# Eight buffers of gathered tokens, four blocks of gated results, and gather indices one per job in a routed expert layer

## The diff under test

The buffers of gathered tokens become eight (`ROWS_AHEAD`), while weights and gates keep four; the blocks of gated results become four (`YGS`), and `gated` of tile k waits for the add of tile k-4. GpSimd starts with eight fetches, and fetches tile q+8 ahead of the add of tile q. Ranking, steps and indices of tile 4+i are done in job i, whether that job is a tile or a dense block. To make room, some small tiles share memory with others that are not in use at the time (`over`, `filled`, `below_rank` in `hit`; the statistics of the last norm in `h`); the instructions on them are the same.

```diff
+ROWS_AHEAD = 8
+YGS = 4
...
-        xg = sb("xg", [P, AHEAD, KC, XROW])
+        xg = sb("xg", [P, ROWS_AHEAD, KC, XROW])
...
-        yg = early_sb[:, 0:2 * W].rearrange("p (b c d) -> p b c d", b=2, c=KC)
+        yg = early_sb[:, 0:YGS * W].rearrange("p (b c d) -> p b c d", b=YGS, c=KC)
...
             def fetch_rows(q):
 
                 pool.wait_ge(idx_done, q + 1)
-                if q >= AHEAD:
-                    pool.wait_ge(gate_done, q - AHEAD + 1)
+                if q >= ROWS_AHEAD:
+                    pool.wait_ge(gate_done, q - ROWS_AHEAD + 1)
...
-            for q in range(AHEAD):
+            for q in range(ROWS_AHEAD):
                 fetch_rows(q)
             for q in range(NQ):
-                if q + AHEAD < NQ:
-                    fetch_rows(q + AHEAD)
+                if q + ROWS_AHEAD < NQ:
+                    fetch_rows(q + ROWS_AHEAD)
                 add_rows(q)
...
-                if (q := tile_at(i)) is not None and q + AHEAD < NQ:
-                    ranks(q + AHEAD)
+                if AHEAD + i < NQ:
+                    ranks(AHEAD + i)
...
-                    if k > 1:
-                        dve.wait_ge(added, 16 * KC * (k - 1))
-                    nc.vector.tensor_tensor(yg[:, k % 2, :, :], pe_ps[:, 5, 0:W].rearrange("p (c d) -> p c d", d=D),
+                    if k >= YGS:
+                        dve.wait_ge(added, 16 * KC * (k - YGS + 1))
+                    nc.vector.tensor_tensor(yg[:, k % YGS, :, :], pe_ps[:, 5, 0:W].rearrange("p (c d) -> p c d", d=D),
...
-                q = tile_at(i)
-                further = q is not None and q + AHEAD < NQ
+                further = AHEAD + i < NQ
                 if further:
-                    steps_of(q + AHEAD)
+                    steps_of(AHEAD + i)
...
                 if further:
-                    indices(q + AHEAD)
+                    indices(AHEAD + i)
```

More of the change, by code:

```diff
@@ L936, in experts @@
         dense_gate = sb("dense_gate", [P, ND, NCH])
-        over = sb("over", [P, NE, NE])
-        filled = sb("filled", [P, NE, TOK // W])
+        over = hit[:, 2, 0:NE * NE].rearrange("p (e n) -> p e n", n=NE)
+        filled = hit[:, 1, 0:NE * (TOK // W)].rearrange("p (e n) -> p e n", n=TOK // W)
         passed = sb("passed", [P, NQ, NE])
@@ L946, in experts @@
         junk = h[:, 0:4, :].rearrange("p (b x) s -> p b (x s)", b=2)
-        below_rank = sb("below_rank", [P, KC, P])
+        below_rank = hit[:, 0, :].rearrange("p (k n) -> p k n", n=P)
         begin, grow, mine, less = (sb(n, [P, 2]) for n in ("begin", "grow", "mine", "less"))
@@ L964, in experts @@
         yt = oT[:, 0:2, :]
-        yg = early_sb[:, 0:2 * W].rearrange("p (b c d) -> p b c d", b=2, c=KC)
+        yg = early_sb[:, 0:YGS * W].rearrange("p (b c d) -> p b c d", b=YGS, c=KC)
         fin = ysh[:].rearrange("p (c d) -> p c d", d=D)
         back = x1l[:].rearrange("p (c d) -> p c d", d=D)
[L968 to L971, removed]
+        bst2 = h[:, 0, 0:6 * NCH].rearrange("p (c k) -> p c k", k=6)
+        bag2 = h[:, 0, 6 * NCH:8 * NCH].rearrange("p (c k) -> p c k", k=2)
+        nw2 = h[:, 0, 8 * NCH:12 * NCH].rearrange("p (k c) -> p k c", k=4)
+        shift2 = h[:, 0, 12 * NCH:13 * NCH]
         tab_in, built, pad_out = sem("tab_in"), sem("built"), sem("pad_out")
@@ L981, in experts @@
         step_done, g_done, idx_done = sem("step_done"), sem("g_done"), sem("idx_done")
-        xg_in = [sem(f"xg_in{b}") for b in range(AHEAD)]
+        xg_in = [sem(f"xg_in{b}") for b in range(ROWS_AHEAD)]
         wt_in = [sem(f"wt_in{b}") for b in range(AHEAD)]
@@ L1099, in fetch_rows @@
                 pool.wait_ge(idx_done, q + 1)
-                if q >= AHEAD:
-                    pool.wait_ge(gate_done, q - AHEAD + 1)
+                if q >= ROWS_AHEAD:
+                    pool.wait_ge(gate_done, q - ROWS_AHEAD + 1)
                 for k in range(KC):
                     nc.gpsimd.indirect_dma_start(
-                        out=xg[:, q % AHEAD, k, :], out_offset=None, in_=xd,
-                        in_offset=bass.IndirectOffsetOnAxis(ap=idx[:, q, k:k + 1], axis=0)).then_inc(xg_in[q % AHEAD], 16)
+                        out=xg[:, q % ROWS_AHEAD, k, :], out_offset=None, in_=xd,
+                        in_offset=bass.IndirectOffsetOnAxis(ap=idx[:, q, k:k + 1], axis=0)).then_inc(xg_in[q % ROWS_AHEAD], 16)
             def add_rows(q):
@@ L1114, in add_rows @@
                         out=accd, out_offset=bass.IndirectOffsetOnAxis(ap=idx[:, q, k:k + 1], axis=0),
-                        in_=yg[:, q % 2, k, :], in_offset=None, compute_op=ALU.add).then_inc(added, 16)
+                        in_=yg[:, q % YGS, k, :], in_offset=None, compute_op=ALU.add).then_inc(added, 16)
             pool.wait_ge(xd_out, 32 * NB)
             pool.wait_ge(pad_out, 16 * (NB + 2))
-            for q in range(AHEAD):
+            for q in range(ROWS_AHEAD):
                 fetch_rows(q)
             for q in range(NQ):
-                if q + AHEAD < NQ:
-                    fetch_rows(q + AHEAD)
+                if q + ROWS_AHEAD < NQ:
+                    fetch_rows(q + ROWS_AHEAD)
                 add_rows(q)
@@ L1303, in rows_in @@
             def rows_in(q):
-                pe.wait_ge(xg_in[q % AHEAD], 16 * KC * (q // AHEAD + 1))
+                pe.wait_ge(xg_in[q % ROWS_AHEAD], 16 * KC * (q // ROWS_AHEAD + 1))
                 if q > 0:
@@ L1309, in rows_in @@
                 for k in range(KC):
-                    last = nc.tensor.transpose(pe_ps[:, 6, P * k:P * (k + 1)], xg[:, q % AHEAD, k, 0:D], id_sb)
+                    last = nc.tensor.transpose(pe_ps[:, 6, P * k:P * (k + 1)], xg[:, q % ROWS_AHEAD, k, 0:D], id_sb)
                 last.then_inc(tin_done, 1)
@@ L1466, in _ @@
             dve.drain()
-            nc.vector.tensor_tensor(over[:], key[:].unsqueeze(1).to_broadcast([P, NE, NE]),
+            nc.vector.tensor_tensor(over, key[:].unsqueeze(1).to_broadcast([P, NE, NE]),
                                     key[:].unsqueeze(2).to_broadcast([P, NE, NE]), ALU.is_gt)
             dve.drain()
-            nc.vector.tensor_reduce(stand[:], over[:], AX.X, ALU.add)
+            nc.vector.tensor_reduce(stand[:], over, AX.X, ALU.add)
             dve.drain()
@@ L1479, in _ @@
             nc.vector.tensor_reduce(dense_e[:], passed[:, 0:ND, :], AX.X, ALU.add)
-            nc.vector.tensor_tensor(filled[:], nexp[:].unsqueeze(2).to_broadcast([P, NE, TOK // W]),
+            nc.vector.tensor_tensor(filled, nexp[:].unsqueeze(2).to_broadcast([P, NE, TOK // W]),
                                     fulls.unsqueeze(1).to_broadcast([P, NE, TOK // W]), ALU.is_gt)
@@ L1483, in _ @@
             nc.vector.tensor_scalar(dense_row[:], dense_e[:], float(P), None, ALU.mult).then_inc(dense_found, 1)
-            nc.vector.tensor_reduce(tiles[:], filled[:], AX.X, ALU.add)
+            nc.vector.tensor_reduce(tiles[:], filled, AX.X, ALU.add)
             cols = ncol[:, 0:NS].rearrange("p (e c) -> p e c", e=NE)
@@ L1549, in rows_low @@
                     dve.wait_ge(out_done, job_of[q - AHEAD] + 1)
-                nc.vector.tensor_tensor(gmul[:], xg[:, q % AHEAD, :, D:XROW],
+                nc.vector.tensor_tensor(gmul[:], xg[:, q % ROWS_AHEAD, :, D:XROW],
                                         onehot[:, q, :].unsqueeze(1).to_broadcast([P, KC, NE]), ALU.mult)
```

## What the kernel has to compute

```python
scores = softmax(xf @ gate_weight.T).T               # 8 experts x 4096 tokens
vals, idx = top_k(scores.reshape(-1), 2 * 4096)      # the 8192 best pairs (expert, token)
gate = zeros((8, 4096)).at[idx // 4096, idx % 4096].add(vals)
h = gelu(einsum('sd,edf->esf', xf, W1) + b1)         # 128 -> 512, for each expert
y = einsum('esf,efd->esd', h, W2) + b2               # 512 -> 128
out = einsum('es,esd->sd', gate, y)
out = out + gelu(xf @ Ws1 + bs1) @ Ws2 + bs2         # shared expert
x = layernorm(x + out)
```

## The kernel as it stood

| what | value |
|---|---|
| time, median of three runs | 828.19 us (827.25 to 833.21) |
| profiled execution, own time | 832.39 us |
| its span | 830.7 us, 16216 instructions |
| mean granted TensorE clock | 0.956 of full speed |
| TensorE matmul busy | 716.2 us (86%) |
| VectorE busy | 576.8 us (69%) |
| ScalarE busy | 526.4 us (63%) |
| GpSimd busy | 447.1 us (54%) |

### Its profile

The page is one execution under the profiler, slowest core; times in us unless marked ns, Lnnn a source line. Parts: engine busy times, 40 slices in busy tenths (PEclk is TensorE's granted clock), DMA queues, the critical chain, the costliest instruction groups (busy, mean ns, idle before and its releaser), DMA issues. The chain is left out here.

```text
span 830.7 us, 16216 instructions
## 1 busy us (share of the span) xinstructions
PE 716.2 (86%) x4873; PEld 519.9 (63%) x4873; DVE 576.8 (69%) x1605; ACT 526.4 (63%) x1078; POOL 447.1 (54%) x646
## 2 busy tenths in 40 slices
PE   4799999999999999989997678889999799799910
PEld 1566665665656656656564455688888688688810
DVE  2767777776777776767763656658877587687656
ACT  1267757666667566666767565528878587778804
POOL 5255546644656456555545755431776577667520
PEclk8689999999999999999999979999999999999975
DMA  3412224215232142332410900081756476657243
GB/s 100 101 33 52 59 51 122 66 36 137 51 120 52 31 127 58 80 82 51 110 33 15 290 15 1 1 325 26 207 157 187 130 190 187 186 139 193 23 115 101
DMA packets 52903, 83.88 MB, mean 101 GB/s; under 512 B 10560, under 2 KB 35008, under 8 KB 47840
## 3 DMA queue, kind: packets, MB, share of 16 engines
q1 hardware_dynamic: 42624, 75.17, 30.9%
q0 software_dynamic: 10208, 7.85, 6.2%
HBM read 51.51 MB, written 18.90 MB: 85 GB/s over the span
## 5 line engine op out<-in xcount | busy, mean ns | idle before, releaser
L603 ACT ACTIVATE pexp<-ps 128x512 f32<-128x512 f32 (+1 forms) x384 | 194.3, 529 | 131.9 <-PE ps L704 128.2
L822 DVE TENSOR_REDUCE rmax<-ps 128x2 f32<-128x256 f32 (+3 forms) x256 | 207.7, 820 | 86.3 <-PE ps L691 82.4
L580 POOL TENSOR_SCALAR_AFFINE_SELECT pexp<-pexp 128x256 f32<-128x256 f32 x256 | 98.3, 408 | 173.2 <-ACT pexp L603 170.0
L704 PE MATMUL ps<-qk,km 128*128 128x512 f32 (+3 forms) x512 | 176.5, 390 | 1.7 <-ACT pexp L603 1.5
L687 PE MATMUL ps<-km,qk 128*128 128x128 f32 (+3 forms) x512 | 134.0, 344 | 9.3 <-DVE rmax L822 4.6
L704 PEld LDWEIGHTS ps<-qk,km 128*128 128x128 f32 x512 | 88.7, 191 | 78.0 <-ACT pexp L603 61.5
L1113 POOL DMA_INDIRECT accd<-early_sb,idx x58 | 94.6, 1632 | 62.7 <-DVE early_sb L1574 35.1
L1564 DVE TENSOR_TENSOR hl<-h,hh 128x256 fp32r<-128x256 f32 (+1 forms) x180 | 90.5, 518 | 34.4 <-ACT hh L1192 31.9
L687 PEld LDWEIGHTS ps<-km,qk 128*128 128x128 f32 x512 | 88.4, 195 | 23.2 <-DVE rmax L822 8.8
L718 PE MATMUL ps<-pexp,vaug 128*32 128x512 f32 (+3 forms) x1024 | 94.8, 444 | 3.0 <-POOL pexp L580 3.0
L1103 POOL DMA_INDIRECT xg<-xd,idx x58 | 59.4, 1023 | 46.4 <-DVE idx L1539 30.6
(11 more groups left out here) (225 smaller groups left out, 1543.8 us busy)
## 6 DMA issues: line engine op xcount, KB each, us to landing
w_more<-wd SPq DMA_DIRECT2D x15, 1026.5 KB, 5.5
w_own<-wd SPq DMA_DIRECT2D x14, 1026.5 KB, 6.0
qk<-den SPq DMA_DIRECT2D x96, 128.0 KB, 2.4
wd<-w_own SPq DMA_DIRECT2D x8, 1024.0 KB, 6.3
w_stage<-w SPq DMA_DIRECT2D x18, 256.0 KB, 6.2
dense_w<-wd SPq DMA_DIRECT2D x2, 1026.5 KB, 6.4
xq<-xT SPq DMA_DIRECT2D x8, 256.0 KB, 3.3
xv<-xT SPq DMA_DIRECT2D x8, 256.0 KB, 2.9
```

Of the source, the lines that this page charges most:

```text
L580: nc.gpsimd.affine_select(out=blk, in_=blk, compare_op=ALU.is_ge, fill=0.0, base=0, pattern=[[0, 2], [1, P]], channel_multiplier=-1).then_ ...
L603: nc.scalar.activation(pexp[:, g % 2, u, first:first + width], ps[:, 3 + k, 0:width], ACT.Exp, scale=SCALE).then_inc(b_exp, 1)
L704: last = nc.tensor.matmul(ps[:, 3 + k, at:at + S - P * i], km[:, g, u, P * i:P * (i + 1)], qk[:, g, P * i:S], start=(at == 0), stop=True, ...
L822: nc.vector.tensor_reduce(rmax[:, g % 2, i, 2 * jp:2 * jp + 2], scores, AX.X, ALU.max).then_inc(a_max, 1)
```

## Expected

The prediction took GpSimd's serial chain of adds as the limit, ending near 788 to 790 us instead of 798.1, with the 32 us after it unchanged. Taking 9 to 10 us off 828.2 gave 818.5 us, between 810 and 828.

## Timing with the edit

Slower: a run takes 0.9% more time than it did.

The changed kernel took 838.35 us (median of four runs, 837.51 to 843.10) against 829.92 us of the kernel before in four runs: ratio 1.009, 95% interval 1.0049 to 1.013. It is slower by about 7.5 us by the ratio (8.4 by the medians), where 818.5 us was forecast. Its profiled execution took 838.75 us, with a span of 836.9 us.

The account below looks back on a forecast made before the run.

Parts of the forecast that it names:

- the 10.6 us that TensorE lost in front of tiles: Stage of 45 jobs: TensorE's waits before a tile's first multiplication; four blocks were to take most of 10.6 us back.
- the chain as the limit: End of the 45 jobs: GpSimd's serial adds then limit, ending at 798.1 us before and near 788 to 790 after.
- The earlier indices and the eight token buffers move work rather than remove it: Stage of 45 jobs: same 29 rankings, early groups a little longer, late ones shorter; no size given.
- were hardly waited for: GpSimd's fetches of tokens in the 45 jobs: claimed to be hardly waited for; no size given.
- the pace: GpSimd's chain of adds: about 7.4 us a tile up to tile 24, 6 us for the last ones, both estimates.
- the 788 us forecast for the last landing: End of GpSimd's chain of adds: forecast near 788 to 790 us, where it had been 798.1 us.
- The rival that the prediction named: GpSimd's 28 adds stay at 7.75 us, end at 798 us, time stays 828 us; within 1% given 0.41.

Follow-up runs that it names:

- the first four experiments: Changed kernel with six token buffers (ratio 1.0064) or light weights (0.9908); kernel before with four blocks alone (1.001) or rankings one per job alone (1.0109).
- all six experiments: The first four experiments, plus the changed kernel with rankings put back late (ratio 1.06) and with four token buffers (ratio 1.0051).
- the four runs with the same rankings: Changed kernel with six token buffers (ratio 1.0064), four token buffers (1.0051) or light weights (0.9908); kernel before with rankings one per job alone (1.0109).

## Looking back

### Why the prediction was wrong

**Main cause.** The stage of 45 jobs ends with 29 indirect adds into DRAM, of which each waits for the landing of the one before. The change shortens none of them; it lets the products run ahead of them, and it delays what they need at their start. A period is the time from one tile's first add to the next tile's, and "after the selection" counts from VectorE's write of the selected pairs. From the first add to the last issued, the chain took 207.9 us (591.24 to 799.15) where it had taken 211.7 (581.39 to 793.09), but it began 9.85 us later. It therefore ended 6.1 us later, at 804.3 us, and the measured ratio is 1.009 (838.35 against 829.92 us). The part that costs is the ranking and index work moved into the dense jobs: with that alone put into the kernel before, the time was 844.2 us beside 832.4 us, ratio 1.0109 (1.0044 to 1.0174), while four blocks alone gave 1.001 (0.9967 to 1.0052).

**Right in part: the deeper blocks take TensorE's wait away.** The forecast was that most of the 10.6 us that TensorE lost in front of tiles would come back. With four blocks put alone into the kernel before, this wait fell to 1.3 us, but 7.0 us of waits for tokens came in its place. In the changed kernel it fell to 6.2 us. From the block of the first tile to that of the last, the changed kernel needs 194.9 us (586.47 to 781.34) instead of 205.6 (581.12 to 786.71). That these 10.7 us are so near to the 10.6 is luck: the first block came 5.4 us later, since rankings had moved in front of it, and the last one 5.4 us sooner.

**Right: these microseconds count only as far as the chain of adds ends earlier.** The prediction named the chain as the limit. In the changed kernel the last block was ready 5.4 us sooner, and its add was issued 6.1 us later. With four blocks in the kernel before and nothing else, the last block came 3.2 us sooner after the selection and the time did not move: 834.45 us beside 832.38 us, ratio 1.001. In the changed kernel GpSimd's wait for its own adds rose from 16.0 to 31.7 us while VectorE's for them fell from 14.9 to 6.0 us: the wait moved from one engine to the other.

**Wrong: the start of the chain.** "The earlier indices and the eight token buffers move work rather than remove it", with early groups a little longer and late ones shorter, was priced at nothing, and the first add left at 581.4 us. The sum over all jobs is indeed about the same, but the chain consumes the early tiles as they come, so what is put there is paid, and what is saved at the end, where blocks lie ready for 18 us, is not given back. The add of tile 8 came 9.3 us later (654.49 instead of 645.22), and so did its block, 9.2 us. Of this, 2.4 us had passed before the first job and belong to that execution (0.8 us before the selection, 1.6 us of a lower clock). Rankings in the first two dense jobs account for 2.9 us (the block of tile 0 came as much later with the early rankings put alone into the kernel before: 50.2 us after the selection instead of 47.3) and the longer groups for 3.8 (four of 15.76 instead of 14.83 us). From tile 8 to the last tile the chain then won 3.2 us back. In the kernels with early rankings the block of tile 8 came 113 us after the selection (114.9 in the changed kernel's own trace), in the kernel before and the one with four blocks alone 107. The kernel with the early rankings alone also gives the small tiles memory of their own, as the kernel before does, so sharing it is not the cause.

**Wrong: that the fetches cost nothing.** They "were hardly waited for" as TensorE saw it: no wait of TensorE for tokens stands among the waits of the kernel before. In GpSimd's queue the first add now stands behind the fetches of tiles 4 to 8, whose indices come one per job (it had stood behind that of tile 4 at most), and was issued 4.8 us after its block. With six or four token buffers instead of eight it was issued 0.3 us after it, and the ratios were 1.0064 and 1.0051 instead of 1.009; the intervals overlap, so how much of the 7.5 us is the queue's stays open. That such a queue can cost far more was shown with the rankings put back and eight buffers kept: 887.1 us, ratio 1.06, with 88.2 us of GpSimd's idle time put down to indices.

**Mis-sized: the pace.** The chain was put at 7.4 us a tile up to tile 24 and 6 us after, 201.6 us in all. The kernel before took 7.83 us in each of its first 24 periods, and with four blocks put alone 7.79 us: deeper blocks did not quicken the adds. In the changed kernel, whose fetches run eight tiles ahead, the last fetch stands ahead of the add of tile 20 and not of tile 24. The first 20 periods, each with a fetch, took 8.01 us each (591.24 to 751.44), the last eight 5.96, together 207.9. This miss of 6.3 us and that of the start, 9.85, are the whole distance between the 788 us forecast for the last landing and 804.3.

**Why the pace is what it is.** The second add of a tile took 7.8 and 7.1 us to land at 656.42 and 666.94 us, but 3.2 us at the end, when no weights are loaded. With most of the weights of later tiles left unloaded the changed kernel took 826.4 us, 1.8% less, and the 20 periods from tile 8 on took 135.9 instead of 144.7 us. The last block came 4.2 us sooner after the selection, the last tile's add 15.1 us sooner. The gathers were still there, so it is the loads that stretch the landings. The Trainium skill says under "Queues, rings and completion order" of "DMA: Bandwidth & Descriptors" that every DMA engine takes turns between the queues that have work, a packet at a time. The light weights agree with that: less work on SyncE's queue, earlier landings on GpSimd's (they would agree with other ways of sharing too).

**The rival that the prediction named** was the chain at its early pace of 7.75 us for all 28 periods, said to end at 798 us and to leave the time at 828 us. Its sum takes an issue for a landing: 581.4 and 217 us give 798.4 us as the time when the last tile's first add would be issued, and that add's second half landed 5.0 to 5.1 us after the issue of the first in both kernels, so the chain would have ended near 803.5 us and the time near 833.5. The pace was near 7.75 us only while weights were loaded (8.01, then 5.96). That 803.5 is so near to the measured 804.3 us is luck, since the later start is not in it.

### What to carry to other kernels

Where a serial chain of transfers ends a stage, price a change by the chain: when its first link can start, and what each link takes. Deeper buffers in front of it only let the producer finish sooner and wait longer, and work moved from late to early in the stage is not neutral, because the chain feels it early and has no use for it late. On an engine that works its queue in order, a fetch far ahead must not stand in front of work that is ready unless what the fetch needs is sure to be there.

### What the runs showed of the hardware

A tile's second indirect add, of 128 rows, landed 3.2 to 3.6 us after its issue at the end of the stage, and 4.5 to 8.5 us after it in the middle, where loads of 1 MB run (on the chains that ended last, before and changed); the loads were the larger part of the traffic. The views by windows, 560 to 780 us, of the changed kernel and then of the one with light weights (the last three numbers: granted clock, busy share of the DMA engines, GB/s):

```profile
560.00:780.00 220.00, 206.53 (x1344) 181.88 (x1343) 171.37 (x563) 175.27 (x400) 135.51 (x103) 1.00 0.58 153
```

```profile
560.00:780.00 220.00, 207.74 (x1355) 183.23 (x1354) 172.14 (x566) 175.58 (x401) 145.83 (x108) 1.00 0.30 45
```

Executions of one kernel lie further apart than the effects looked for here (the kernel before took 824.4 to 836.7 us in the 19 runs by which the ratios of the first four experiments go), which is why the shares of rankings and queue could not be split by times alone.

In the changed kernel's trace TensorE's work in front of the first job (transposes and rankings) ran at the lower clock level for longer than before: in windows of 2 us its granted clock was 0.50 (the lower level, 1.2 GHz) in the three from 546 to 552 us, in the kernel before only in the one from 546 to 548 us, and the mean of 540 to 560 us was 0.83, against 0.91 before and in all six experiments. TensorE had stood idle for 2.26 us in front of the first ranking, but so it had, for 2.25 to 2.27 us, in every other trace, so the gap alone does not explain the difference; its cause stays open. The index of tile 3 came 27.7 us after the selection instead of 26.1. These 1.6 us are in the 2.4 us named above; in the four runs with the same rankings that index came after 26.1 us.
